# Quantised layer of a four-block network: rounding by the exponent's bits, normalisation on ScalarE, the product with the block scales on GpSimd

## The chip, the cores and the metric

One core of one Trainium2 chip. The metric is the device time of one execution, in microseconds (us); less is better. Engines: TensorE (PE; PEld is its weight load), VectorE (DVE), ScalarE (ACT), GpSimd (POOL), SyncE (SP).

## The reference, cut to what matters

The network has four blocks of attention and feed-forward on x, 128 sequences of 64 tokens of 128 numbers. The change concerns one layer, the feed-forward of the third block: the normalised x and the weight are quantised in blocks of 32 numbers to a grid of six-bit floats, multiplied, and added to x through a gate.

```python
_GRID = jnp.asarray(_build_fp6_e2m3_grid())   # m/8 below 1; (1+m/8)*2**(e-1), e = 1, 2, 3; both signs

def _nearest_on_grid(x, grid):
    idx = jnp.clip(jnp.searchsorted(grid, x), 0, grid.shape[0] - 1)
    idx_lo = jnp.maximum(idx - 1, 0)
    v_hi = grid[idx]
    v_lo = grid[idx_lo]
    return jnp.where(jnp.abs(x - v_lo) <= jnp.abs(x - v_hi), v_lo, v_hi)

def _mx_quantize(t, eps=1e-30):
    rows, K = t.shape
    blocks = t.reshape(rows, K // BLOCK_SIZE, BLOCK_SIZE)
    scales = jnp.maximum(jnp.max(jnp.abs(blocks), axis=-1) / FP6_E2M3_MAX, eps)
    q = _nearest_on_grid(blocks / scales[..., None], _GRID)
    return (q, scales)
...
xq, xs = _mx_quantize(x2)
wq, ws = _mx_quantize(w2)
xd = (xq * xs[..., None]).reshape(x2.shape)
wd = (wq * ws[..., None]).reshape(w2.shape)
out = xd @ wd.T + bias
```

On the grid the step is 1/8 below 2, 1/4 from 2 to 4 and 1/2 from 4 to 7.5; a number half-way goes to the lower neighbour.

## The kernel before, in words

x stays in SBUF for the whole kernel (`k.x`: 128 partitions, 64 tiles of 128 numbers). The layers are functions that run one after the other, each in a block of its own with a program for each engine. The layer here is `quantized_ffn`, from line 2338. It takes the 64 tiles in 16 rounds of T = 4, so one instruction on a round's data has 128 partitions and 512 elements. Two sets of buffers alternate (`p`); the scratch tensors of the quantisation exist once.

The order of work is what the engines' programs say; semaphores hold them together. A call such as `v.wait_ge(*steps.now(r))` waits until a counter has all its counts of round r; `ago(r, 2)` is the same for round r - 2.

VectorE goes by `staggered` (line 119). Round r's `main` (line 2428) does, in this order:
- the statistics of round r + 2: four `bn_stats` (L199) and four `bn_aggr` (L203), into mean and variance;
- the quantisation of round r + 1 (`front`, line 2417, and `quantize`, line 2369). Its sixteen steps: largest absolute value of each block (L2376), scale (L2378), reciprocal (L2380), product with the reciprocal (L2382); then the rounding from L2384 to L2399: the absolute value, two comparisons that find whether it is at least 2 and at least 4, a factor made from them, the product with the factor, rounding to an integer by adding and subtracting 1.5 x 2^23, and the correction of ties; and the product with the scales, in L2400 and L2402, which writes `xd`;
- the normalisation of round r + 2 (`finish`, L210): four instructions of 128 elements, (x - mean) x rstd;
- the residual sum of round r (L2436), which reads the matmul's result from PSUM and adds it, times the gate, to x.

Each step that reads the one before it waits for its semaphore. GpSimd (`every_round`, line 81) does, for round r + 1, variance + eps (L215) and the power -1/2 (L218), both of four elements per partition, and then for round r the sum x + bias (L2449), as soon as round r is normalised. ScalarE copies the transposed `xd` from PSUM to SBUF (L2462). TensorE transposes the four tiles of `xd` (L2476) and multiplies them with the weight (L2481).

Ahead of the rounds the weight goes through `quantize` too, padded to 512 elements, and is transposed (L2469) and copied (L2457). Since `staggered` quantises round 0 between the statistics of rounds 0 and 1, the first rounds have little to overlap with.

Of the kernel before, what the change touches and what calls it, by code (L numbers as in the profile page):

```python
# [2337 lines left out]
def quantized_ffn(k, io):  # L2338
# [5 lines left out]
    STEPS = 16  # L2344
    MAGIC = 1.5 * 2.0 ** 23
    with ExitStack() as ctx:
# [9 lines left out]
        scratch = {n: m.sb(n, [P, NBLK, BLK]) for n in ("y", "a", "t", "u", "f", "q", "d")}  # L2356
# [6 lines left out]
        biased, added = sg("biased"), sg("added")  # L2363
        loaded, w_steps = k.once("weights", 32), k.once("w_quantized", STEPS)
        prep, w_turned, w_copied = k.once("prep_dve", 2), k.once("w_turned", 1), k.once("w_copied", 1)
        block = ctx.enter_context(nc.Block())

        def quantize(v, src, dst, done, r):

            y, a, t, u, f, q, d = (scratch[n][:, :, :] for n in ("y", "a", "t", "u", "f", "q", "d"))  # L2370
            src = src.rearrange("p t (b e) -> p (t b) e", e=BLK)
            dst = dst.rearrange("p t (b e) -> p (t b) e", e=BLK)
# [18 lines left out]
            v.tensor_tensor(y, y, f, ALU.mult).then_inc(done.sem, 1)  # L2391
            v.wait_ge(*done.now(r, 9))
            v.tensor_scalar(q, y, MAGIC, MAGIC, ALU.add, ALU.subtract).then_inc(done.sem, 1)
            v.scalar_tensor_tensor(f, t, 0.25, u, ALU.mult, ALU.add).then_inc(done.sem, 1)
            v.wait_ge(*done.now(r, 11))
            v.tensor_tensor(d, q, y, ALU.subtract).then_inc(done.sem, 1)
            v.tensor_scalar(f, f, 0.125, 0.125, ALU.mult, ALU.subtract).then_inc(done.sem, 1)
            v.wait_ge(*done.now(r, 13))
            v.scalar_tensor_tensor(q, d, 0.5, q, ALU.is_ge, ALU.subtract).then_inc(done.sem, 1)  # L2399
            v.tensor_tensor(f, f, wide(sc), ALU.mult).then_inc(done.sem, 1)  # L2400
            v.wait_ge(*done.now(r, 15))
            v.tensor_tensor(dst, q, f, ALU.mult).then_inc(done.sem, 1)  # L2402
# [7 lines left out]
        def _(v):  # L2410
            opens(v, *norm.opened_by_vector(), steps, added)
# [11 lines left out]
            def next_norm_steps(r, p, step=None):  # L2423
                if step != "finish":
                    norm.statistics(v, r, p)
                if step != "statistics":
                    norm.finish(v, r, p)
# [10 lines left out]
            staggered(v, next_norm_steps, front, main)  # L2438

        @block.gpsimd  # L2440
        def _(g):
            opens(g, norm.eps_added, norm.rstd, biased)
            g.wait_ge(*prep.now(0))

# [7 lines left out]

        @block.scalar
        def _(a):
            opens(a, xT_ready)
# [340 lines left out]
```

## Time and profile before

| | us |
|---|---|
| median of 3 runs | 3076.94 (3072.78 to 3086.07) |
| profiled execution, its own time | 3080.11 |
| its span, first to last instruction | 3078.3 |
| busy in the span: TensorE / VectorE / ScalarE / GpSimd | 2106.8 / 1642.9 / 990.2 / 519.4 |
| the quantised layer in it | 225.6, from 2063.9 to 2289.5 |

The profile is of one execution on the chip. Rows of the timeline give the start of an instruction from the span's start, its duration, the engine, the line and the tensors as out<-in; "x4" means that four of a kind are merged into one row, and a bracket at the end tells how long the engine had been idle and what ended it. Rows of a group give the count, the busy time in all and the mean duration in ns, and behind the bar the idle time before them and what ended it. An instruction's duration includes time in which it was held up after its start.

### The profile page before, as it was taken

What the parts mean: (1) busy time and instruction counts of PE and PEld (TensorE: products, weight loads), DVE (VectorE), ACT (ScalarE), POOL (GpSimd) and SP (SyncE); (2) the same over time, 40 slices, a digit from 0 to 9 for tenths busy, and PEclk for the clock granted to TensorE, in tenths of its full rate; (3) what the DMA queues carried; (4) which work ended last, traced back from release to release, by engine and by line L of the source; (5) the groups of instructions that cost most, each with busy time, mean ns of one, the idle gap of its engine ahead of it and who ended that gap; (6) DMA issues with size and microseconds to landing.
All of it is one profiled execution on the core that took longest, in us unless ns stands there. A gap on an engine that the chain in (4) does not pass through costs nothing. (4 is left out here: it accounts for less than half of the span.)

```text
span 3078.3 us, 48536 instructions
## 1 busy us (share of the span) xinstructions
PE 2106.8 (68%) x16126; PEld 1424.5 (46%) x16126; DVE 1642.9 (53%) x3977; ACT 990.2 (32%) x1463; POOL 519.4 (17%) x686
## 2 busy tenths in 40 slices
PE   3730777566665777769889999972225655699997
PEld 1210444445553444446645555541115555466665
DVE  1310666445554999975355555559975556222220
ACT  2200222222333666644345555440001111133332
POOL 2100000004442001003122212202221212100110
PEclk8655899787876999989999999995556666699999
DMA  4012000230001000000033332310000000000001
GB/s 109 0 18 48 0 0 0 70 101 1 0 0 19 2 0 0 0 4 0 28 98 81 85 85 81 83 42 0 0 5 0 0 0 0 24 0 0 0 0 55
DMA packets 142266, 80.12 MB, mean 26 GB/s; under 512 B 93824, under 2 KB 124848, under 8 KB 142192
## 3 DMA queue, kind: packets, MB, share of 16 engines
q1 hardware_dynamic: 142192, 79.15, 9.8%
q8 instruction: 44, 0.72, 0.1%
q14 instruction: 30, 0.25, 0.0%
HBM read 49.21 MB, written 29.91 MB: 26 GB/s over the span
## 5 line engine op out<-in xcount | busy, mean ns | idle before, releaser
L1818 PEld LDWEIGHTS l3f_out<-l3f_w,l3f_hid 128*128 128x128 f32 x1536 | 196.6, 192 | 76.7 <-issue 76.7
L1761 ACT ACTIVATE l3f_hid<-l3f_hidden,l3f_b 128x512 f32<-128x512 f32 x192 | 131.9, 687 | 212.7 <-PE l3f_hidden L1808 212.7
L1818 PE MATMUL l3f_out<-l3f_w,l3f_hid 128*128 128x128 f32 x1536 | 197.3, 275 | 0.0
L1711 DVE SCALAR_TENSOR_TENSOR all_x<-l3f_out,all_gate,all_x 128x512 f32 (+1 forms) x16 | 12.0, 751 | 292.0 <-PE l3f_out L1818 292.0
L2154 PE MATMUL l2x_ctx<-all_cT,l2x_w_k 128*128 (+1 forms) x1024 | 131.3, 281 | 1.4 <-ACT l2x_kA L2077 1.1
L1808 PE MATMUL l3f_hidden<-l3f_ze,l3f_w 128*128 128x512 f32 x256 | 131.0, 594 | 0.0
L2154 PEld LDWEIGHTS l2x_ctx<-all_cT,l2x_w_k 128*128 128x128 f32 x1024 | 119.1, 191 | 14.2 <-issue 11.7
L2167 PE MATMUL l2x_ctx<-l2x_w_v,l2x_cT 128*64 128x512 f32 x512 | 124.0, 605 | 2.3 <-ACT l2x_kA L2077 1.5
L1948 POOL TENSOR_TENSOR l2x_pos<-l2x_pos,l2x_barred 128x512 f32<-128x512 f32 x64 | 82.7, 1293 | 253.2 <-DMA l2x_pos<-score_by_offset 174.3
L2476 PE MATMUL l2f_turned<-all_ident,l2f_xd 128*128 128x128 f32 x64 | 17.8, 434 | 149.3 <-DVE l2f_xd L2402 149.3
L2146 PE MATMUL l2x_posb<-l2x_w_pos,l2x_zT 128*32 128x380 f32 x1024 | 98.8, 504 | 24.0 <-ACT l2x_zT L233 21.0
L1540 PE MATMUL l1x_scores<-l1x_kb,l1x_qT 64*64 64x512 f32 x512 | 81.3, 708 | 46.5 <-ACT l1x_kb L1443 44.8
L1462 ACT ACTIVATE l1x_pT<-l1x_pt 128x1024 f32<-128x1024 f32 x64 | 65.5, 1024 | 135.5 <-PE l1x_pt L1548 135.5
L2077 ACT ACTIVATE l2x_kA<-l2x_ctx 128x1024 f32<-128x1024 f32 x64 | 65.5, 1024 | 133.8 <-PE l2x_ctx L2154 133.8
L2004 DVE TENSOR_TENSOR l2x_pr<-l2x_sc,l2x_top 128x512 f32<-128x512 f32 x64 | 44.3, 693 | 108.9 <-PE l2x_bank_pt L2186 108.7
L1548 PE MATMUL l1x_pt<-all_ident,l1x_pr 128*128 128x128 f32 x512 | 69.0, 278 | 44.1 <-ACT l1x_pr L1457 44.1
L1998 DVE TENSOR_TENSOR l2x_sc<-l2x_bank_s,l2x_pos 128x512 f32<-128x512 f32 x64 | 44.2, 691 | 101.0 <-PE l2x_bank_s L2178 101.0
L1362 DVE TENSOR_TENSOR l1x_sc<-l1x_scores,l1x_bias 128x1024 f32<-128x1024 f32 x64 | 78.0, 1219 | 23.6 <-PE l1x_scores L1540 23.5
L1056 POOL TENSOR_TENSOR l0r_kb<-l0r_kT,all_by 128x256 f32<-128x256 f32 x128 | 74.5, 618 | 79.2 <-ACT l0r_kT L1141 79.2
L2084 ACT ACTIVATE l2x_cV<-l2x_ctx 128x1024 f32<-128x1024 f32 x64 | 65.5, 1023 | 69.0 <-PE l2x_ctx L2167 69.0
L1548 PEld LDWEIGHTS l1x_pt<-all_ident,l1x_pr 128*128 128x128 f32 x512 | 56.0, 141 | 66.0 <-ACT l1x_pr L1457 48.6
L2476 PEld LDWEIGHTS l2f_turned<-all_ident,l2f_xd 128*128 128x128 f32 x64 | 11.4, 217 | 153.9 <-DVE l2f_xd L2402 137.5
(437 smaller groups left out, 5187.1 us busy)
## 6 DMA issues: line engine op xcount, KB each, us to landing
score_by_offset<-l2x_offset_term SPq DMA_DIRECT2D x64, 380.0 KB, 2.3
l2x_pos<-score_by_offset SPq DMA_DIRECT2D x256, 64.0 KB, 2.0
l0e_w<-in_L_ffn_e_W_dram SPq DMA_DIRECT2D x32, 256.0 KB, 3.0
l_delta<-rows SPq DMA_DIRECT2D x32, 128.0 KB
l0e_wg<-in_L_ffn_e_Wg_dram SPq DMA_DIRECT2D x16, 256.0 KB, 3.6
out_dram<-all_x SPq DMA_DIRECT2D x4, 1024.0 KB, 9.2
l3f_w<-in_L_ffn_w_dram SPq DMA_DIRECT2D x4, 256.0 KB
l1x_bias<-rel_by_query SPq DMA_DIRECT2D x2, 256.0 KB, 4.4
```

The lines of the kernel that those rows point to most:

```text
L1056: last = g.tensor_tensor(kb[p][:, b, :, :], kT[:, b, :].unsqueeze(1).broadcast_to([P, H, SL]), k.by8[:, :].unsqueeze(2).broadcast_to([P, H ...
L1362: v.tensor_tensor(sc[:, :, :], s_bank[:, :].rearrange("p (h s) -> p h s", h=H), bias[:, :, :], ALU.add).then_inc(shifted_in.sem, 1)
L1462: a.activation(pT[:, :, :], pt_bank[:, :].rearrange("p (g q) -> p g q", g=HP), ACT.Identity)\
L1540: last = pe.matmul(s_bank[rows, half * 512:(half + 1) * 512], qT[p][part, b * S:(b + 1) * S], kb[p][part, b, :, :].rearrange("p h s -> p ( ...
L1548: last = pe.transpose(pt_bank[:, g * P:(g + 1) * P], pr[t % 2][:, 2 * g:2 * g + 2, :].rearrange("p h s -> p (h s)"), k.ident[:, :])
L1761: a.activation(hid[n % HB][:, :], hidden_banks[n % HB][:, :], func, bias=b1[:, e, c:c + 1]).then_inc(activated.sem, 1)
L1808: pe.matmul(hidden_banks[n % HB][:, :], w1[src][:, c * P:(c + 1) * P], z_of(src, p)[:, :], start=True, stop=True).then_inc(hidden.sem, 1)
L1818: last = pe.matmul(out_bank[p][:, t * D:(t + 1) * D], hid[o % HB][:, t * P:(t + 1) * P], w2[order[e]][:, c, :], start=(o == 0 and t == 0), ...
L1948: g.tensor_tensor(pos[p][:, t, :, :], pos[p][:, t, :, :], barred[p][:, t, :].unsqueeze(1).broadcast_to([P, H, S]), ALU.add)\
L2146: last = pe.matmul(pos_bank[32 * g:32 * (g + 1), n * 512:n * 512 + ROW // 2], norm.zT[p][:, t * P + G * g:t * P + G * (g + 1)], w_pos[:, 4 ...
L2154: last = pe.matmul(ctx_bank[:, h * P:(h + 1) * P], w_k[:, h, :], tokens(r, t), start=True, stop=True)
L2167: last = pe.matmul(ctx_bank[h2 * S:(h2 + 1) * S, b * 512:(b + 1) * 512], cT[p][:, t * P + b * S:t * P + (b + 1) * S], w_v[:, h2 * 4:h2 * 4 ...
```

## The change

- The rounding takes the exponent of the scaled number y by its bits: e is y AND 0x7F800000, read as a float and at least 1, so e is 1, 2 or 4. Adding 1.5 x 2^20 x e and taking it away again rounds to multiples of e/8. Ahead of that, y is lowered by a tiny part of e, so that ties go down. The quantisation is nine steps now, and ends with q in units of the grid.
- The product of q with the block scales is a function of its own, `rescale`: on GpSimd for the rounds, at the start of `main` and ahead of the bias sum, and on VectorE for the weight. A new counter, `xd_ready`, tells VectorE (which overwrites q and the scales next) and TensorE of it.
- The normalisation is x x rstd + (-mean x rstd), four activations on ScalarE with the scale and the bias from SBUF. GpSimd makes -mean and -mean x rstd behind the power, in two more instructions of four elements. ScalarE does it ahead of the copy of the round before.
- VectorE's `finish` is gone.

```diff
-    STEPS = 16
-    MAGIC = 1.5 * 2.0 ** 23
+    STEPS = 9
+    TO_GRID = 1.5 * 2.0 ** 20
+    BELOW = 0.75 * 2.0 ** -23
+    EXPONENT = 0x7F800000
...
-        def quantize(v, src, dst, done, r):
+        def quantize(v, src, done, r):
...
-            v.tensor_tensor(y, src, wide(inv), ALU.mult).then_inc(done.sem, 1)
+            v.tensor_tensor(y[:, :, :], src, wide(inv), ALU.mult).then_inc(done.sem, 1)
             v.wait_ge(*done.now(r, 4))
-            v.scalar_tensor_tensor(a, y, -1.0, y, ALU.mult, ALU.max).then_inc(done.sem, 1)
+            v.tensor_scalar(e[:, :, :].bitcast(I32), y[:, :, :].bitcast(I32), EXPONENT, None, ALU.bitwise_and)\
+                .then_inc(done.sem, 1)
             v.wait_ge(*done.now(r, 5))
-            v.tensor_scalar(t, a, 2.0, -4.0, ALU.is_ge, ALU.mult).then_inc(done.sem, 1)
-            v.tensor_scalar(u, a, 4.0, -2.0, ALU.is_ge, ALU.mult).then_inc(done.sem, 1)
+            v.tensor_scalar(e[:, :, :], e[:, :, :], 1.0, None, ALU.max).then_inc(done.sem, 1)
+            v.wait_ge(*done.now(r, 6))
+            v.scalar_tensor_tensor(y_low[:, :, :], e[:, :, :], -BELOW, y[:, :, :], ALU.mult, ALU.add)\
+                .then_inc(done.sem, 1)
             v.wait_ge(*done.now(r, 7))
-            v.scalar_tensor_tensor(f, t, 8.0, u, ALU.add, ALU.add).then_inc(done.sem, 1)
+            v.scalar_tensor_tensor(f[:, :, :], e[:, :, :], TO_GRID, y_low[:, :, :], ALU.mult, ALU.add).then_inc(done.sem, 1)
             v.wait_ge(*done.now(r, 8))
...
+            v.scalar_tensor_tensor(q[:, :, :], e[:, :, :], -TO_GRID, f[:, :, :], ALU.mult, ALU.add).then_inc(done.sem, 1)
+
+        def rescale(eng, dst):
+
+            return eng.tensor_tensor(dst.rearrange("p t (b e) -> p (t b) e", e=BLK), q[:, :, :],
+                                     sc[:, :].unsqueeze(2).broadcast_to([P, NBLK, BLK]), ALU.mult)
...
-            quantize(v, raw[:, :, :], w_q[:, :, :], w_steps, 0)
+            quantize(v, raw[:, :, :], w_steps, 0)
+            v.wait_ge(*w_steps.now(0))
+            rescale(v, w_q[:, :, :]).then_inc(w_done.sem, 1)
+            v.wait_ge(*w_done.now(0))
 
             def front(r, p):
                 v.wait_ge(*norm.normed.now(r))
-                v.wait_ge(*turned.ago(r, 2))
-                quantize(v, norm.z[p][:, :, :], xd[p][:, :, :], steps, r)
+                v.wait_ge(*xd_ready.ago(r, 1))
+                quantize(v, norm.z[p][:, :, :], steps, r)
...
             def main(r, p, next_front, next_norm):
-                next_norm("statistics")
+                next_norm()
                 next_front()
-                next_norm("finish")
                 v.wait_ge(*projected.now(r))
                 v.wait_ge(*biased.now(r))
...
-            staggered(v, next_norm_steps, front, main)
+            def statistics(r, p):
+                v.wait_ge(*norm.moments.ago(r, 1))
+                k.paced(v)
+                norm.statistics(v, r, p)
+            staggered(v, statistics, front, main)
 
         @block.gpsimd
...
+            def front(r, p):
+                norm.pool(g, r, p)
+                g.wait_ge(*norm.rstd.now(r))
+                g.tensor_tensor(centre[:, :], norm.mv[p][:, :, 0], minus_one[:, :], ALU.mult).then_inc(centred.sem, 1)
+                g.wait_ge(*centred.now(r))
+                g.tensor_tensor(shift[p][:, :], centre[:, :], norm.rs[p][:, :], ALU.mult).then_inc(shift_ready.sem, 1)
 
             def main(r, p):
-                g.wait_ge(*norm.normed.now(r))
+                g.wait_ge(*turned.ago(r, 2))
+                g.wait_ge(*steps.now(r))
+                rescale(g, xd[p][:, :, :]).then_inc(xd_ready.sem, 1)
                 k.paced(g)
                 xr = k.x[:, bass.ds(r * T, T), :]
                 g.tensor_tensor(xr, xr, bias_gated[:, :].unsqueeze(1).broadcast_to([P, T, D]), ALU.add)\
                     .then_inc(biased.sem, 1)
-            every_round(g, lambda r, p: norm.pool(g, r, p), main)
+            every_round(g, front, main)
 
         @block.scalar
...
-            def front(r, p):
+            def normalise(r, p):
+                a.wait_ge(*shift_ready.now(r))
+                a.wait_ge(*steps.ago(r, 2, 4))
+                k.paced(a)
+                for t in range(T):
+                    a.activation(norm.z[p][:, t, :], k.x[:, r * T + t, :], ACT.Identity,
+                                 bias=shift[p][:, t:t + 1], scale=norm.rs[p][:, t:t + 1]).then_inc(norm.normed.sem, 1)
+
+            def main(r, p):
                 a.wait_ge(*projected.ago(r, 2))
                 a.wait_ge(*turned.now(r))
                 a.activation(xT[p][:, :], q_banks[p][:, :], ACT.Identity).then_inc(xT_ready.sem, 1)
-            every_round(a, front, nothing)
+            every_round(a, normalise, main)
 
         @block.tensor
...
             def main(r, p):
                 pe.wait_ge(*xT_ready.ago(r, 2))
-                pe.wait_ge(*steps.now(r))
+                pe.wait_ge(*xd_ready.now(r))
```

## Rows read from the trace of the kernel before

**Rows 1.** Busy time of each engine in the quantised layer's stretch, with the columns' names.

```profile
core 0: us, PE busy (x) PEld busy (x) DVE busy (x) ACT busy (x) POOL busy (x), PEclk, DMA share, GB/s
2063.90:2289.50 225.60, 51.39 (x193) 40.10 (x193) 207.12 (x482) 9.83 (x17) 43.61 (x48) 0.50 0.00 1
```

**Rows 2.** Groups of instructions, TensorE's transposes of this layer.

```profile
L2476 PE MATMUL l2f_turned<-all_ident,l2f_xd 128*128 128x128 f32 x64 | 17.8, 434 | 149.3 <-DVE l2f_xd L2402 149.3
```

**Rows 3.** Timeline of one round: start, duration, engine, line, operation, out<-in.

```profile
2119.99 0.74 DVE L2436 SCALAR_TENSOR_TENSOR all_x<-l2f_out,all_gate,all_x 128x512 f32 x1
...
2120.65 0.86 DVE L199 BATCH_NORM_STATS2 l2f_st<-all_x 128x6 f32 x4
...
2121.95 0.68 DVE L2376 TENSOR_REDUCE l2f_amax<-l2f_z 128x16 f32<-128x512 f32 x1
2122.11 0.20 POOL L215 TENSOR_TENSOR l2f_ve<-l2f_mv,all_eps 128x4 f32<-128x4 f32 x1 [10.77 <-DVE l2f_mv L203]
...
2123.16 0.69 DVE L2382 TENSOR_TENSOR l2f_y<-l2f_z,l2f_inv 128x512 f32<-128x512 f32 x1
2123.38 1.59 POOL L2449 TENSOR_TENSOR all_x<-all_x,l2f_bias_gated 128x512 f32 x1
2123.88 1.63 DVE L2384 SCALAR_TENSOR_TENSOR l2f_a<-l2f_y 128x512 f32<-128x512 f32 x1
2125.55 0.43 DVE L2386 TENSOR_SCALAR l2f_t<-l2f_a 128x512 f32<-128x512 f32 x1
2125.89 0.42 DVE L2387 TENSOR_SCALAR l2f_u<-l2f_a 128x512 f32<-128x512 f32 x1
2126.35 0.69 DVE L2389 SCALAR_TENSOR_TENSOR l2f_f<-l2f_t,l2f_u 128x512 f32<-128x512 f32 x1
...
2131.25 0.69 DVE L2402 TENSOR_TENSOR l2f_xd<-l2f_q,l2f_f 128x512 f32<-128x512 f32 x1
2131.86 1.11 DVE L210 TENSOR_SCALAR l2f_z<-all_x,l2f_mv,l2f_rs 128x128 f32 x4
...
2132.88 0.75 DVE L2436 SCALAR_TENSOR_TENSOR all_x<-l2f_out,all_gate,all_x 128x512 f32 x1
```

**Rows 4.** Timeline near the layer's end: GpSimd's bias sum beside VectorE.

```profile
2274.88 0.75 DVE L2436 SCALAR_TENSOR_TENSOR all_x<-l2f_out,all_gate,all_x 128x512 f32 x1
2275.15 1.27 POOL L2449 TENSOR_TENSOR all_x<-all_x,l2f_bias_gated 128x512 f32<-128x512 f32 x1 [8.18 <-DVE l2f_z L210]
...
2275.54 0.68 DVE L2376 TENSOR_REDUCE l2f_amax<-l2f_z 128x16 f32<-128x512 f32 x1
```

**Rows 5.** Groups of instructions, forms kept apart: prices from other layers.

```profile
L1056 POOL TENSOR_TENSOR l0r_kb<-l0r_kT,all_by 128x256 f32<-128x256 f32 x128 | 74.5, 618 | 79.2 <-ACT l0r_kT L1141 79.2
...
L2647 ACT ACTIVATE l3x_zw<-l3x_zT,l3x_w_col 128x512 f32<-128x512 f32 x16 | 12.9, 803 | 0.0
...
L1141 ACT ACTIVATE l0r_kT<-l0r_bank_k,l0r_bk 128x128 f32<-128x128 f32 x16 | 5.9, 366 | 27.3 <-PE l0r_bank_k L1171 27.3
```

**Rows 6.** Timeline of the layer's start: the weight's reduction, the first moments, the first power.

```profile
2067.64 0.69 DVE L2376 TENSOR_REDUCE l2f_amax<-l2f_raw 128x16 f32<-128x512 f32 x1
...
2077.62 0.38 DVE L203 BATCH_NORM_AGGREGATE l2f_mv<-l2f_st 128x2 f32<-128x6 f32 x4
...
2078.43 1.02 POOL L218 TENSOR_TENSOR l2f_rs<-l2f_ve,all_minus_half 128x4 f32<-128x4 f32 x1
```

**Rows 7.** Timeline of the layer's tail, from the last product to the last residual sum.

```profile
2283.93 0.69 DVE L2402 TENSOR_TENSOR l2f_xd<-l2f_q,l2f_f 128x512 f32<-128x512 f32 x1
...
2284.76 1.08 PE L2476 MATMUL l2f_turned<-all_ident,l2f_xd 128*128 128x128 f32 x4 [6.76 <-DVE l2f_xd L2402]
2285.94 0.60 ACT L2462 ACTIVATE l2f_xT<-l2f_turned 128x512 f32<-128x512 f32 x1 [10.14 <-PE l2f_turned L2476]
...
2286.68 2.05 PE L2481 MATMUL l2f_out<-l2f_wT,l2f_xT 128*128 128x128 f32 x8 [0.84 <-ACT l2f_xT L2462]
...
2288.77 0.75 DVE L2436 SCALAR_TENSOR_TENSOR all_x<-l2f_out,all_gate,all_x 128x512 f32<-128x512 f32 x1 [3.49 <-PE l2f_out L2481]
```

More of the change, by code:

```diff
@@ L2355, in quantized_ffn @@
         norm = Norm(k, m, None, z_read=k.counter("quantized", STEPS))
-        scratch = {n: m.sb(n, [P, NBLK, BLK]) for n in ("y", "a", "t", "u", "f", "q", "d")}
+        y, y_low, e, f, q = (m.sb(n, [P, NBLK, BLK]) for n in ("y", "y_low", "e", "f", "q"))
+        minus_one = m.sb("minus_one", [P, T])
+        centre = m.sb("centre", [P, T])
+        shift = [m.sb(f"shift{p}", [P, T]) for p in range(2)]
         amax, sc, inv = (m.sb(n, [P, NBLK]) for n in ("amax", "sc", "inv"))
@@ L2363, in quantized_ffn @@
         biased, added = sg("biased"), sg("added")
+        centred, shift_ready = sg("centred"), sg("shift_ready")
         loaded, w_steps = k.once("weights", 32), k.once("w_quantized", STEPS)
+        cleared, w_done, xd_ready = k.once("cleared", 1), k.once("w_rescaled", 1), sg("xd_ready")
         prep, w_turned, w_copied = k.once("prep_dve", 2), k.once("w_turned", 1), k.once("w_copied", 1)
         block = ctx.enter_context(nc.Block())
-        def quantize(v, src, dst, done, r):
-            y, a, t, u, f, q, d = (scratch[n][:, :, :] for n in ("y", "a", "t", "u", "f", "q", "d"))
+        def quantize(v, src, done, r):
             src = src.rearrange("p t (b e) -> p (t b) e", e=BLK)
-            dst = dst.rearrange("p t (b e) -> p (t b) e", e=BLK)
             def wide(x):
@@ L2390, in quantize @@
             v.wait_ge(*done.now(r, 8))
[L2391 to L2402, printed above, removed]
+            v.scalar_tensor_tensor(q[:, :, :], e[:, :, :], -TO_GRID, f[:, :, :], ALU.mult, ALU.add).then_inc(done.sem, 1)
+        def rescale(eng, dst):
+            return eng.tensor_tensor(dst.rearrange("p t (b e) -> p (t b) e", e=BLK), q[:, :, :],
+                                     sc[:, :].unsqueeze(2).broadcast_to([P, NBLK, BLK]), ALU.mult)
@@ L2410, in _ @@
         def _(v):
-            opens(v, *norm.opened_by_vector(), steps, added)
+            opens(v, norm.stats, norm.moments, steps, added)
             v.memset(raw[:, 1:T, :], 0.0).then_inc(prep.sem, 1)
@@ L2415, in _ @@
             v.wait_ge(*prep.now(0))
-            quantize(v, raw[:, :, :], w_q[:, :, :], w_steps, 0)
+            quantize(v, raw[:, :, :], w_steps, 0)
+            v.wait_ge(*w_steps.now(0))
+            rescale(v, w_q[:, :, :]).then_inc(w_done.sem, 1)
+            v.wait_ge(*w_done.now(0))
             def front(r, p):
                 v.wait_ge(*norm.normed.now(r))
-                v.wait_ge(*turned.ago(r, 2))
-                quantize(v, norm.z[p][:, :, :], xd[p][:, :, :], steps, r)
[L2423 to L2427, printed above, removed]
+                v.wait_ge(*xd_ready.ago(r, 1))
+                quantize(v, norm.z[p][:, :, :], steps, r)
             def main(r, p, next_front, next_norm):
-                next_norm("statistics")
+                next_norm()
                 next_front()
-                next_norm("finish")
                 v.wait_ge(*projected.now(r))
@@ L2437, in main @@
                                        k.gate[:, 6:7], xr, ALU.mult, ALU.add).then_inc(added.sem, 1)
-            staggered(v, next_norm_steps, front, main)
+            def statistics(r, p):
[3 more added lines that the diff above has]
+            staggered(v, statistics, front, main)
         @block.gpsimd
         def _(g):
-            opens(g, norm.eps_added, norm.rstd, biased)
+            opens(g, norm.eps_added, norm.rstd, centred, shift_ready, xd_ready, biased)
+            g.memset(minus_one[:, :], -1.0).then_inc(cleared.sem, 1)
             g.wait_ge(*prep.now(0))
+            g.wait_ge(*cleared.now(0))
+            def front(r, p):
[4 more added lines that the diff above has]
+                g.tensor_tensor(shift[p][:, :], centre[:, :], norm.rs[p][:, :], ALU.mult).then_inc(shift_ready.sem, 1)
             def main(r, p):
-                g.wait_ge(*norm.normed.now(r))
+                g.wait_ge(*turned.ago(r, 2))
+                g.wait_ge(*steps.now(r))
+                rescale(g, xd[p][:, :, :]).then_inc(xd_ready.sem, 1)
                 k.paced(g)
@@ L2467, in _ @@
             opens(pe, turned, projected)
-            pe.wait_ge(*w_steps.now(0))
+            pe.wait_ge(*w_done.now(0))
             pe.transpose(q_banks[0][:, 0:P], w_q[:, 0, :], k.ident[:, :]).then_inc(w_turned.sem, 1)
```

2 lines of the change are left out of this document (1 added, 1 removed).

## The prediction

> **What bounds the kernel now.** I read the stretch of the quantised layer first, because the layers of this kernel run one after the other: what this stretch loses, the end loses, unless the next layer gives it back. The layer takes 225.6 us, and VectorE is busy for 207.1 of them, while TensorE has 51.4, ScalarE 9.8 and GpSimd 43.6 [rows 1]. The groups of lines say who waits for whom: TensorE's transposes wait 149.3 us in all for the product that VectorE writes last, at L2402 [rows 2]. The timeline of one round shows VectorE without a gap: the next round's residual sum (L2436) starts 12.89 us after this one's, and each instruction starts as its predecessor ends [rows 3]. TensorE has its low clock all along, 0.50 granted, which is 1.2 of 2.4 GHz [rows 1]; its work lies beside VectorE's, so that costs only in the tail. So the layer is VectorE's list of instructions times 16 rounds, and the change shortens this list.
>
> **One stall in the round** matters for what follows. GpSimd's bias sum (L2449) starts while VectorE's L2382 runs and takes 1.59 us; VectorE's next instruction, L2384, then takes 1.63 us, though it is of the kind that takes 0.69 in L2389 [rows 3]. L2384 ends 0.54 us after L2449: the two engines held each other off, one whole instruction at a time. It isn't so for every pair. At the end of the layer L2449 runs beside a residual sum with one operand in PSUM (0.75 us, nothing lost) and beside the whole of a reduction (0.68 us, nothing lost), and takes 1.27 us itself [rows 4]. So what hurts here is a VectorE instruction with two SBUF tensors.
>
> **The new round on VectorE**, by spacings from start to start [rows 3]. Residual sum to statistics 0.66. Statistics to reduction 1.30. Reduction, scale and reciprocal up to the first product 1.21. That product 0.72 when no one stalls it. The bit mask and the maximum: each is one tensor and a constant, like L2387, 0.46 up to a successor that depends on it; both 0.92. Three instructions with two tensors: 0.72, 0.72 and, ahead of one that doesn't depend on it, 0.61 (as L2402). The sum is 6.86 us instead of 12.89. The normalisation (1.02 from L210 to L2436) and the product with the scales have left the list, and so has the stall, for the reason below.
>
> The trace has no bit mask on a tensor of this size. Its floor is the 0.43 us of L2386, its ceiling the 0.69 of L2389 [rows 3]; I take 0.43, since it has one tensor and a constant as L2386 has. Ceiling for mask and maximum together: 0.26 x 2 x 17 = 9 us.
>
> **What now runs beside it, round r, from the moment E when VectorE goes on behind its ninth step.** GpSimd waits for that step and for nothing else. Its product: as L2449 it is 1.27 us for 512 elements [rows 4], and a product whose second factor is repeated along the innermost axis, as the scales are, took 618 ns for 256 elements, at the same rate [rows 5]. With 0.08 for VectorE's last step to end, and 0.15 to notice the semaphore (0.43 from L203's end to L218's start, less L215's 0.20 and one gap of 0.08 [rows 3, 6]), it ends at E + 1.5. Queued behind it on GpSimd: the bias sum, to E + 2.7, then the normalisation's four small instructions for round r + 2.
> - VectorE meanwhile does the residual sum of r - 1 and the statistics of r + 2 and needs the product's end, a new wait, only at E + 1.96. So the wait costs nothing, with 0.46 to spare. The reduction runs to E + 2.66 without minding the bias sum [rows 4]; the first instruction with two tensors comes at E + 3.2, when GpSimd's long ones are over. That is why the old stall goes.
> - The small instructions: sum and power end 1.45 after the moments (2078.00 to 2079.45, L203 to L218) [rows 6]; two more products of four elements, new, at 0.20 each as L215 [rows 3] plus 0.08 of waiting each. They end near E + 4.6 and meet the mask and the maximum. Each can hold VectorE for at most its own 0.2. I take 0.2 a round; the bounds are 0 and 0.6.
> - ScalarE normalises with four instructions of 128 elements. The trace has 366 ns at that width with one operand per partition, and 803 ns at 512 elements with two [rows 5]. So 1.5 to 3.2 us for the four; I take 2.0, nearer the row of the same width. They end at E + 6.7 (E + 7.9 at worst) and are needed at E + 9.0, the next round's reduction. The copy of round r + 1 is queued behind them and isn't ready to start until E + 9.6. Nothing is late.
> - TensorE: from the product's end to the end of its matmuls 4.1 us (2284.62 to 2288.73) [rows 7]: E + 5.6, needed at E + 7.06. Covered by 1.4 us; without that cover each us too much is a us of every round.
>
> So a round takes 6.86 + 0.2 = 7.06 us.
>
> On GpSimd against VectorE the rows give 1.27 us against 0.69 for the same elements [rows 3, 4]. The Trainium skill ("GPSIMD Engine Reference", Engine selection) speaks against this move: elementwise work belongs on VectorE, GpSimd being about twice as slow. The trace agrees on the prices; by that rule alone the move would be a loss of 0.58 us a round, 9 us. By the list it takes 0.61 off the bound engine and lands under 1.96 us of other work.
>
> **The sum**, in the profile's time. The weights' reduction starts at 2067.64 [rows 6], unchanged. Their quantisation is 4.90 (the items above from the reduction on) + 0.11 (its last step now has a dependent) + 0.72 for the product, still on VectorE: statistics start at 2073.4. Round 0 has nothing to hide behind: statistics 1.30, GpSimd 2.0, ScalarE 2.0, quantisation 4.90: E(0) = 2083.6. Round 1 likewise, since GpSimd takes its small instructions first: statistics 1.30, then 2.0 and 2.0, then 4.90 + 0.2: E(1) = 2094.0. Thirteen rounds of 7.06: E(14) = 2185.8. The last has no statistics to cover the product: 1.5, then 4.90, and 0.4 for the bias sum met by the scale's instruction: E(15) = 2192.6. Then 1.5 for the product and 4.9 for transposes, copy, matmuls and residual sum (2284.62 to 2289.52) [rows 7]: 2199.0. Before it ended at 2289.5. **The gain is 90.5 us.** The next layer's loads follow this end and it starts with everything idle, as before.
>
> The profiled execution took 3080.11 us (span 3078.3), 3.2 above the median of the runs, 3076.94. The gain is taken off the median: **2986 us**. With small products, stalls and both unknowns at their floors the gain is 93.5 (2983.5); with the mask at its ceiling (9), 0.4 more stall in 14 rounds (5.6) and slow normalisations in the two open rounds (2.6) it is 73 (3004). The runs themselves lay from 4 below to 9 above their median. The forecast's own range is 2976 to 3004.
>
> **Rivals.**
> - *The two engines hold each other off after all.* No row shows statistics (L199, L203) beside a long GpSimd instruction. If they are held, VectorE stands from its residual sum's end, E + 0.66, to the bias sum's end, E + 2.7: 2.04 us in 14 rounds, 28.6 us, so 3015. Against it: they read one tensor, as the reduction does, which lost nothing [rows 4]. The Trainium skill ("SBUF — State Buffer", Who interferes with whom) says that an instruction of VectorE with at most one SBUF input, outside its two-port modes, doesn't contend; by it this rival would cost nothing, the trace agrees for the reduction, and no row here shows it for the statistics. Chance 0.18.
> - *The product takes twice as long*, 2.54 us: the reduction waits to E + 2.8 (0.8), and the bias sum then catches the scale's instruction (0.5): 1.3 x 14 = 18 us, 3004. The repeated factor of the nearest row [rows 5] speaks against it. Chance 0.07.
> - *Slower: the product is worked block by block.* Its scale changes every 32 elements, 16 blocks a round. If each block cost 0.6 us, the product would take 9.6 more, of which 0.5 is covered: 9.1 in 14 rounds and 9.6 in the last, 137 us more than forecast: 3123. It decides from about 6.5 us of excess a round, 0.44 a block. Against it: the other layer's product changes its factor 16 times in 0.618 us [rows 5]. Chance 0.03.
> - *The time doesn't arrive*: the layer shortens and the next one starts no sooner or runs slower, about 3077. For it speaks only that layers hand over TensorE's clock; this one leaves it at the low level anyway [rows 1]. Chance 0.02.
>
> **How the numbers follow.** Forecast 0.70, rivals 0.18, 0.07, 0.03 and 0.02. The range runs from 2976, the forecast's floor less the spread of the runs, to 3018, to take in the first rival: it leaves out some 0.05 for the last two and as much of the forecast and its edges, no more than 0.2 in all. A measurement of this kernel can tell about 0.5%, 15 us, from no change: everything but the last two is faster by more. Faster 0.95, same 0.02, slower 0.03.
>
> **What would show it right or wrong.** In the changed kernel residual sums should start 7.0 to 7.3 us apart; the reduction should follow the statistics without a wait for GpSimd or ScalarE; GpSimd's product should take 1.27 us and TensorE's transposes should now wait for it. The mask at 0.43 or 0.69 settles its price. Statistics stretched beyond 0.86 us per four would be the first rival; a reduction idle for GpSimd's product the second; residual sums waiting for L2481's matmuls would mean that the cover of 1.4 us was gone. A layer over 150 us long, or an unchanged one, would make the forecast wrong.

## The result, and the profile after

The changed kernel takes **2984.91 us** (median of 3 runs, 2981.8 to 2990.45) against 3076.94: a ratio of 0.970, with a 95% interval of 0.967 to 0.973. The forecast was 2986.

The profiled execution took 2990.45 us (span 2988.7). These are the busy times of its engines in the quantised layer and in the two layers behind it, with the columns of [rows 1]:

```profile
2066.40:2198.90 132.50, 51.00 (x193) 40.12 (x193) 110.36 (x300) 36.18 (x81) 64.03 (x97) 0.50 0.00 1
2198.90:2566.00 367.10, 208.52 (x1056) 188.29 (x1056) 200.06 (x545) 58.05 (x112) 68.51 (x82) 0.64 0.01 3
2566.00:2988.00 422.00, 366.86 (x2016) 259.95 (x2016) 82.67 (x245) 141.79 (x209) 39.35 (x48) 0.96 0.05 13
```

The layer went from 225.5 us to 132.3, counted from its first load to the end of its last residual sum: 93.2 less. VectorE is still its bound, with 110 of 132 us, and TensorE's clock still stands at 0.50. The two layers behind it took 789.9 us up to the end of the span, 788.8 before, and between 787.7 and 795.7 over all the runs below, so nothing clear of the noise is given back. The profiled executions differ by 89.7 because this layer began 2.5 us later in the second one and the layers behind it were 1.1 longer: the first lies ahead of the change, the second within that scatter. Over all the runs below, in kernels that are the same up to this layer, it began between 2054.3 and 2072.4, while its own length repeats: 132.3 us in both profiled executions of the changed kernel. Small effects are therefore read from the layer's length and the spacing of the residual sums, and the ratios are beside them.

One round of the changed kernel, timeline, to be laid beside [rows 3]:

```profile
2103.36 0.74 DVE L2434 SCALAR_TENSOR_TENSOR all_x<-l2f_out,all_gate,all_x 128x512 f32 x1
2103.52 1.05 POOL L2403 TENSOR_TENSOR l2f_xd<-l2f_q,l2f_sc 128x512 f32<-128x512 f32 x1 [2.66 <-DVE l2f_q L2399]
2104.02 0.86 DVE L199 BATCH_NORM_STATS2 l2f_st<-all_x 128x6 f32 x4
2104.52 1.27 POOL L2462 TENSOR_TENSOR all_x<-all_x,l2f_bias_gated 128x512 f32 x1
...
2105.33 0.69 DVE L2381 TENSOR_REDUCE l2f_amax<-l2f_z 128x16 f32<-128x512 f32 x1
...
2106.03 1.02 POOL L218 TENSOR_TENSOR l2f_rs<-l2f_ve,all_minus_half 128x4 f32<-128x4 f32 x1
2106.05 0.20 DVE L2383 TENSOR_SCALAR l2f_sc<-l2f_amax 128x16 f32<-128x16 f32 x1
...
2106.51 2.05 PE L2502 MATMUL l2f_out<-l2f_wT,l2f_xT 128*128 128x128 f32 x8 [0.78 <-ACT l2f_xT L2483]
2106.57 0.69 DVE L2387 TENSOR_TENSOR l2f_y<-l2f_z,l2f_inv 128x512 f32<-128x512 f32 x1
2107.12 0.20 POOL L2452 TENSOR_TENSOR l2f_centre<-l2f_mv,l2f_minus_one 128x4 f32<-128x4 f32 x1
2107.30 0.43 DVE L2389 TENSOR_SCALAR l2f_e<-l2f_y 128x512 int32<-128x512 int32 x1
2107.40 0.38 POOL L2454 TENSOR_TENSOR l2f_shift<-l2f_centre,l2f_rs 128x4 f32<-128x4 f32 x1
...
2108.08 1.65 ACT L2477 ACTIVATE l2f_z<-all_x,l2f_shift,l2f_rs 128x128 f32 x4 [1.71 <-POOL l2f_shift L2454]
...
2110.28 0.75 DVE L2434 SCALAR_TENSOR_TENSOR all_x<-l2f_out,all_gate,all_x 128x512 f32 x1
```

From residual sum to residual sum it is 6.92 us here and 6.86 in the next round, in turn. GpSimd's two long instructions lie beside the residual sum, the statistics and the reduction, and none of these is longer than in [rows 3, 4] by more than 0.01 us. The residual sum ahead of the last round's quantisation, and the layer's last one:

```profile
2186.05 0.74 DVE L2434 SCALAR_TENSOR_TENSOR all_x<-l2f_out,all_gate,all_x 128x512 f32 x1
2198.06 0.75 DVE L2434 SCALAR_TENSOR_TENSOR all_x<-l2f_out,all_gate,all_x 128x512 f32<-128x512 f32 x1 [4.70 <-PE l2f_out L2502]
```

Groups of the same stretch:

```profile
L2497 PE MATMUL l2f_turned<-all_ident,l2f_xd 128*128 128x128 f32 x64 | 17.8, 434 | 58.1 <-POOL l2f_xd L2403 58.1
...
L2403 POOL TENSOR_TENSOR l2f_xd<-l2f_q,l2f_sc 128x512 f32<-128x512 f32 x16 | 16.8, 1048 | 41.6 <-DVE l2f_q L2399 41.6
...
L2381 DVE TENSOR_REDUCE l2f_amax<-l2f_z 128x16 f32<-128x512 f32 x16 | 10.8, 672 | 6.8 <-ACT l2f_z L2477 6.2 <-POOL l2f_xd L2403 0.6
```

TensorE now waits for GpSimd's product, where it waited for VectorE in [rows 2]. VectorE's reduction, the place where the two new waits are, stands idle for 6.8 us in the whole layer: 6.2 in the two rounds that nothing covers, 0.6 in the last, and nothing in the thirteen between.

### The profile page after: what moved, and what is told of

Its sections match the earlier page's. It is cut to its first block and busy times, and to the rows that moved or that the text cites. A ratio compares the mean times of both kernels' runs of the same rounds, so it can differ in the third digit from the quotient of the medians.

```text
span 2988.7 us, 48544 instructions
## 1 busy us (share of the span) xinstructions
PE 2108.2 (71%) x16126; PEld 1426.6 (48%) x16126; DVE 1546.1 (52%) x3795; ACT 1016.9 (34%) x1527; POOL 539.9 (18%) x735
## 3 DMA queue, kind: packets, MB, share of 16 engines
q1 hardware_dynamic: 142192, 79.15, 10.1%
## 5 line engine op out<-in xcount | busy, mean ns | idle before, releaser
L2154 PEld LDWEIGHTS l2x_ctx<-all_cT,l2x_w_k 128*128 128x128 f32 x1024 | 120.3, 193 | 14.6 <-issue 12.2
L1443 ACT ACTIVATE l1x_kb<-l1x_bank_p,l1x_head_of 128x512 f32<-128x512 f32 x128 | 79.1, 696 | 3.0 <-PE l1x_bank_p L1520 3.0
L1368 DVE TENSOR_TENSOR l1x_pr<-l1x_sc,l1x_top 128x1024 f32<-128x1024 f32 x64 | 78.4, 1225 | 3.2
```

Of the source, the lines that this page charges most:

```text
L1368: v.tensor_tensor(pr[t % 2][:, :, :], sc[:, :, :], top[:, :].unsqueeze(2).broadcast_to([P, H, S]), ALU.subtract)\
L1443: a.activation(kb[p][:, :, j, :], bank_p[:, :].rearrange("p (b s) -> p b s", b=NB), ACT.Identity, scale=head_of_8[:, j:j + 1]).then_inc(kb ...
L2154: last = pe.matmul(ctx_bank[:, h * P:(h + 1) * P], w_k[:, h, :], tokens(r, t), start=True, stop=True)
```

## The experiments

Every ratio is against the kernel before on the same chip (its medians there: 3077.87 for the first four, 3079.92 for the next three, 3075.6 for the three of the last comparison). "Layer" is counted as above, "round" is the spacing of the residual sums.

| run | us, median (range) | ratio, 95% | layer | round |
|---|---|---|---|---|
| bits_alone | 3016.67 (3012.36 to 3026.38) | 0.981 (0.978 to 0.983) | 168.3 | 9.56 |
| normalise_on_vector | 3023.69 (3021.85 to 3025.63) | 0.982 (0.980 to 0.984) | 169.6 | 9.61 |
| product_on_vector | 2993.03 (2990.02 to 2999.13) | 0.972 (0.970 to 0.974) | 142.4 | 7.65 |
| bias_beside_statistics | 3063.94 (3061.02 to 3074.96) | 0.996 (0.994 to 0.997) | 212.1 | 11.96 |
| product_twice | 2996.48 (2988.39 to 2999.78) | 0.973 (0.970 to 0.976) | 143.1 | 7.53 |
| bias_on_the_steps | 2995.87 (2994.11 to 3008.28) | 0.972 (0.969 to 0.975) | 148.2 | 7.97 |
| no_lowering | 2979.96 (2975.72 to 2983.1) | 0.968 (0.965 to 0.970) | 120.1 | 6.17 |
| again | 2985.68 (2979.69 to 2986.4) | 0.9698 (0.9683 to 0.9712) | 132.3 | 6.89 |
| statistics_first | 2974.05 (2969.93 to 2980.48) | 0.9664 (0.9650 to 0.9678) | 123.3 | 6.89 |
| bias_by_tensore | 2965.93 (2963.09 to 2972.75) | 0.9643 (0.9628 to 0.9658) | 115.8 | 6.40 |
| whole_factor | 2985.58 (one run) | | 132.7 | 6.88 |

### The three parts, one at a time

**bits_alone** is the kernel before with the new rounding only; the product with the scales is a tenth step on VectorE:

```diff
-    STEPS = 16
+    STEPS = 10
...
+            v.tensor_scalar(e[:, :, :].bitcast(I32), y[:, :, :].bitcast(I32), EXPONENT, None, ALU.bitwise_and)\
+                .then_inc(done.sem, 1)
...
+            v.tensor_tensor(dst.rearrange("p t (b e) -> p (t b) e", e=BLK), q[:, :, :], wide(sc), ALU.mult)\
+                .then_inc(done.sem, 1)
```

> The kernel before with one part of the change alone: the rounding by the exponent's bits, the product with the scales as a tenth step on VectorE, the normalisation left on VectorE. Theory: the list gives 8.60 us a round, and GpSimd's bias sum still starts during the first product and holds the next instruction for 0.94, so 9.5 us instead of 12.9; the kernel gains 3.35 x 15 + 2.6 = 53 us. Rival (the stall belongs to the removed instruction, the absolute value, and goes with it): 8.6 us a round, a gain of 67 us.

Rounds of 9.56, as the list says with its old stall in it, and 57.2 us out of the layer. The 53 expected counted 15 rounds; each of the 17 quantisations, the weight's among them, is 3.35 us shorter, which makes 57.0. The stall has only moved to another kind of instruction, the mask:

```profile
2120.70 1.59 POOL L2444 TENSOR_TENSOR all_x<-all_x,l2f_bias_gated 128x512 f32 x1
2121.21 1.37 DVE L2384 TENSOR_SCALAR l2f_e<-l2f_y 128x512 int32<-128x512 int32 x1
2122.61 0.43 DVE L2387 TENSOR_SCALAR l2f_e<-l2f_e 128x512 f32<-128x512 f32 x1
```

**product_on_vector** is the changed kernel with the product back on VectorE; GpSimd's bias sum still waits for the ninth step:

```diff
                 quantize(v, norm.z[p][:, :, :], steps, r)
+                v.wait_ge(*steps.now(r))
+                rescale(v, xd[p][:, :, :]).then_inc(xd_ready.sem, 1)
...
-                rescale(g, xd[p][:, :, :]).then_inc(xd_ready.sem, 1)
```

> The changed kernel with one part undone: the product with the block scales is VectorE's last step again, GpSimd keeps the bias sum and the four small instructions. Theory (VectorE's list is the bound, GpSimd's work is hidden): the list grows by one two-tensor instruction of 0.72 us, so a round takes 6.89 + 0.72 = 7.6 us, and the kernel about 15 x 0.72 = 11 us less 0.6 saved in the tail, so 10 us, more than the changed one. Rival (what the product saves on VectorE it costs again by holding VectorE off): a round stays at 6.9 us and the kernel's time does not move.

Rounds of 7.60 and 7.71, and 10.1 us more in the layer: the product's move is worth 0.76 us a round in this place.

**normalise_on_vector** is the changed kernel with the normalisation back on VectorE (`finish` at its old place, GpSimd's two small products and ScalarE's four activations gone):

```diff
-                next_norm()
+                next_norm("statistics")
                 next_front()
+                next_norm("finish")
...
-            every_round(a, normalise, main)
+            every_round(a, front, nothing)
```

> The changed kernel with one part undone: the normalisation is VectorE's four instructions again, behind the quantisation as before. Theory of the list alone: 6.89 + 1.02 = 7.9 us a round, 15 us more than the changed kernel. Theory of the list with the two engines holding each other off: the four instructions now start just as GpSimd starts the product (1.05 us) and then the bias sum (1.27 us), so VectorE stands for about 2.3 us more and a round takes 10.2 us, 50 us more than the changed kernel.

```profile
2122.36 2.81 DVE L210 TENSOR_SCALAR l2f_z<-all_x,l2f_mv,l2f_rs 128x128 f32 x4
2122.52 1.08 POOL L2399 TENSOR_TENSOR l2f_xd<-l2f_q,l2f_sc 128x512 f32<-128x512 f32 x1 [3.60 <-DVE l2f_q L2395]
2123.56 1.26 POOL L2454 TENSOR_TENSOR all_x<-all_x,l2f_bias_gated 128x512 f32 x1
...
2125.09 0.74 DVE L2431 SCALAR_TENSOR_TENSOR all_x<-l2f_out,all_gate,all_x 128x512 f32 x1
```

The normalisation (1.11 us in [rows 3]) takes 2.81 and ends 0.35 us behind the bias sum: a stall of 1.7 us, less than the 2.3 expected, far more than the list alone. The spacings account for the round: 9.56 of bits_alone, less 0.72 for the product, less the 0.94 that the mask no longer stands beside the bias sum, plus 1.70 here, is 9.60; measured 9.61. So the two moves belong together. Read by the layer's length in the order bits, product, normalisation, the steps are worth 57.2, -1.3 and 37.3 us; in the order bits, normalisation, product they are worth 57.2, 25.9 and 10.1. Both add up to 93.2. The product's move on its own is a small loss, because it lands on the normalisation and brings the bias sum with it, so that a longer stall takes the place of the old one; once the normalisation has left VectorE, it lands on the residual sum and the statistics, which don't mind.

### What can lie beside what

**bias_beside_statistics** is the kernel before; GpSimd's bias sum of round r waits for the normalisation of round r + 1, so that it falls beside the residual sum and the statistics:

```diff
-            def main(r, p):
-                g.wait_ge(*norm.normed.now(r))
+            def main(r, p, later=1):
+                g.wait_ge(*norm.normed.now(r + later))
```

> The kernel before with nothing but GpSimd's order changed: the bias sum of round r waits until round r + 1 is normalised, and so runs beside the residual sum and the statistics, which have one SBUF tensor each. Theory (the 1.63 us of L2384 is GpSimd's instruction in the way, and the bias sum costs nothing beside one-tensor instructions): L2384 falls to 0.69, a round to 11.95 us, the kernel gains 13 us. Rival (the bias sum costs VectorE the same wherever it lies): the stall moves to the statistics, a round stays at 12.9 us, no gain.

```profile
2125.93 1.27 POOL L2449 TENSOR_TENSOR all_x<-all_x,l2f_bias_gated 128x512 f32 x1 [9.17 <-DVE l2f_z L210]
2126.22 0.86 DVE L199 BATCH_NORM_STATS2 l2f_st<-all_x 128x6 f32 x4
...
2129.46 0.69 DVE L2384 SCALAR_TENSOR_TENSOR l2f_a<-l2f_y 128x512 f32<-128x512 f32 x1
```

Against [rows 3] the bias sum is 1.27 instead of 1.59, L2384 0.69 instead of 1.63, the statistics 0.86 as before; rounds of 11.96 instead of 12.89, 13.4 us out of the layer. That is the old stall, taken away alone.

**bias_on_the_steps** does the reverse in the changed kernel:

```diff
             def main(r, p):
+                g.wait_ge(*norm.normed.now(r))
...
                     .then_inc(biased.sem, 1)
+                g.wait_ge(*turned.ago(r, 2))
+                g.wait_ge(*steps.now(r))
+                rescale(g, xd[p][:, :, :]).then_inc(xd_ready.sem, 1)
```

> The changed kernel, with GpSimd's bias sum put ahead of the product and released by the normalisation's end instead of coming behind the product: it falls beside the block reduction's successors, that is the scale instruction, the first product of VectorE and the mask, instead of beside the statistics. The amount of work is the same on every engine. Theory (VectorE's instructions with two operands or of the mask's kind are held while GpSimd's tensor_tensor runs, its statistics are not): 0.7 to 1.2 us more a round, rounds near 7.8 us, about 3000 us. Rival (where the bias sum lies makes no difference): rounds of 6.9, 2985 us.

```profile
2122.73 1.26 POOL L2460 TENSOR_TENSOR all_x<-all_x,l2f_bias_gated 128x512 f32 x1
2122.76 1.53 DVE L2392 TENSOR_SCALAR l2f_e<-l2f_e 128x512 f32<-128x512 f32 x1
```

The maximum, 0.43 us elsewhere, is held by the bias sum and ends 0.30 us behind it: 1.1 us in every round (7.97), 15.9 in the layer. The whole times show it less clearly (2994 to 3008). Which instruction is hit was not foreseen: the small products delay the bias sum to the maximum, past the first product and the mask.

The Trainium skill ("SBUF — State Buffer", Who interferes with whom) has the rule for these runs: VectorE and GpSimd share a pair of ports; instructions of VectorE with two SBUF inputs (beside a GpSimd instruction that reads SBUF), and tensor_scalar in its two-port mode, need it too, whoever comes first keeps it for the whole instruction, and one-input instructions outside that mode don't contend. The traces agree: a two-tensor step (L2384 of the kernel before, 1.63 for 0.69), the mask (1.37 for 0.43), the maximum (1.53 for 0.43) and the normalisation L210 (2.81 for 1.11) were held; the statistics (0.86), the reduction (0.69) and the residual sum with its PSUM operand (0.74) were not.

### The room on GpSimd

**product_twice:**

```diff
                 g.wait_ge(*steps.now(r))
+                rescale(g, spare_xd[:, :, :]).then_inc(spared.sem, 1)
                 rescale(g, xd[p][:, :, :]).then_inc(xd_ready.sem, 1)
```

> The changed kernel, with GpSimd's product with the block scales issued twice a round: the first copy goes into a tensor of its own that nobody reads, the second is the real one. GpSimd gets 1.05 us more a round. Theory (the product was off the path with a slack of about 0.5 to 0.75 us: in the changed kernel it ends 1.21 us after the residual sum begins, and the block reduction that it could hold begins at 1.96): the second product ends near 2.3, the reduction is held by about 0.3 us, the bias sum behind it comes out 1.05 later and holds the scale instruction by about 0.4. Rounds of 7.6 us instead of 6.89, about 11 us more in the layer, 2996 us. Rival (GpSimd's time costs nothing as long as its sum stays below a round: 1.05 + 1.05 + 1.27 + 0.8 is 4.2 of 6.89): rounds of 6.9, 2985 us.

```profile
2122.36 0.74 DVE L2435 SCALAR_TENSOR_TENSOR all_x<-l2f_out,all_gate,all_x 128x512 f32 x1
...
2123.52 1.04 POOL L2404 TENSOR_TENSOR l2f_xd<-l2f_q,l2f_sc 128x512 f32<-128x512 f32 x1
...
2124.53 1.27 POOL L2465 TENSOR_TENSOR all_x<-all_x,l2f_bias_gated 128x512 f32 x1
2124.60 0.69 DVE L2382 TENSOR_REDUCE l2f_amax<-l2f_z 128x16 f32<-128x512 f32 x1 [0.20 <-POOL l2f_xd L2404]
...
2125.32 0.51 DVE L2384 TENSOR_SCALAR l2f_sc<-l2f_amax 128x16 f32<-128x16 f32 x1
```

The reduction starts 2.24 us after the residual sum instead of 1.97, and the scale instruction, held by the late bias sum, takes 0.51 instead of 0.20: together the 0.6 us by which the round grew. So by its timeline the product of the changed kernel has about 0.75 us to spare, and the bias sum behind it 0.26 (it ends at 2105.79, the scale instruction starts at 2106.05), although GpSimd is idle for half the layer.

**whole_factor** asks why the product takes 1.05 us and not the bias sum's 1.27:

```diff
-                rescale(g, xd[p][:, :, :]).then_inc(xd_ready.sem, 1)
+                g.tensor_tensor(xd[p][:, :, :].rearrange("p t (b e) -> p (t b) e", e=BLK), q[:, :, :], f[:, :, :],
+                                ALU.mult).then_inc(xd_ready.sem, 1)
```

> The changed kernel, with GpSimd's product taking as its second factor the tensor f, one value for each element, in place of the block scales, each of which it reads for 32 elements on end (the block scales are thereby left out of the result). Everything else is as it was. Theory (a factor that is repeated saves GpSimd the reading): the product takes 1.25 to 1.27 us, as the bias sum does, instead of 1.05; the rounds stay within 0.1 us of 6.89, since it has about 0.75 us before the block reduction. Rival (the product is shorter for another reason, its place in the round or the multiplication): 1.05 us again.

```profile
L2459 POOL TENSOR_TENSOR l2f_xd<-l2f_q,l2f_f 128x512 f32<-128x512 f32 x16 | 20.2, 1265 | 35.7 <-DVE l2f_q L2399 35.7
```

1265 ns with a whole second factor, 1048 with the repeated one, in the same place; the rounds stay at 6.88. With this price the bias sum ends where the scale instruction starts (at 2108.35 in one round), and that takes 0.18: the 0.26 us of room are used up, and the rounds lose nothing yet.

### What bounds the changed kernel

**no_lowering** takes one step out of VectorE's list:

```diff
-            v.scalar_tensor_tensor(y_low[:, :, :], e[:, :, :], -BELOW, y[:, :, :], ALU.mult, ALU.add)\
-                .then_inc(done.sem, 1)
...
-            v.scalar_tensor_tensor(f[:, :, :], e[:, :, :], TO_GRID, y_low[:, :, :], ALU.mult, ALU.add).then_inc(done.sem, 1)
+            v.scalar_tensor_tensor(f[:, :, :], e[:, :, :], TO_GRID, y[:, :, :], ALU.mult, ALU.add).then_inc(done.sem, 1)
```

> The changed kernel without the step of the rounding that lowers the value a little so that ties go down (ties then go to even, so the quantised values can differ from the reference's in ties): VectorE has 0.72 us less to do in a round, nothing else moves. Theory (VectorE's list alone sets the round): rounds of 6.17 us, 11.5 us less in the layer, about 2973 us. Rival (the chain over GpSimd, TensorE and ScalarE is next, and takes over at once): rounds that stay above 6.5 us, and waits of VectorE on TensorE's sum or on ScalarE's normalisation that are not there now.

Its residual sums, three on end:

```profile
2098.43 0.74 DVE L2430 SCALAR_TENSOR_TENSOR all_x<-l2f_out,all_gate,all_x 128x512 f32 x1
2104.56 0.74 DVE L2430 SCALAR_TENSOR_TENSOR all_x<-l2f_out,all_gate,all_x 128x512 f32 x1
2110.77 0.74 DVE L2430 SCALAR_TENSOR_TENSOR all_x<-l2f_out,all_gate,all_x 128x512 f32 x1
```

Rounds of 6.17 in the mean (6.13 and 6.21 in turn), and 12.2 us out of the layer: 0.72 for 16 rounds and for the weight. The list alone sets the round, and the chain over GpSimd, TensorE and ScalarE isn't the next bound yet.

**again**, **statistics_first** and **bias_by_tensore** were timed together.

> The changed kernel itself once more, on the chip on which the two kernels beside it run, so that they have a time to be set against: 2985 us, rounds of 6.89 us.

It came out at 2985.68 us, with rounds of 6.89 and a layer of 132.3. **statistics_first** changes the order at the start:

```diff
+            statistics(0, 0)
+            statistics(1, 1)
             v.memset(raw[:, 1:T, :], 0.0).then_inc(prep.sem, 1)
...
-            a.wait_ge(*w_turned.now(0))
-            a.activation(wT[:, :], q_banks[0][:, 0:P], ACT.Identity).then_inc(w_copied.sem, 1)
...
+            normalise(0, 0)
+            normalise(1, 1)
+            a.wait_ge(*w_turned.now(0))
+            a.activation(wT[:, :], q_banks[0][:, 0:P], ACT.Identity).then_inc(w_copied.sem, 1)
```

> The changed kernel with the statistics of the first two rounds, and what GpSimd and ScalarE make of them, issued ahead of the quantisation of the weights instead of behind it. In the changed kernel VectorE's first reduction waits 3.86 us for ScalarE's first normalisation and the second one 2.34. Theory (these waits are a start that nothing covers; the weights' quantisation can cover it): both waits go, the layer becomes about 9 us shorter, the rounds stay at 6.89, about 2976 us. Rival (the first rounds wait for something else, the weights' transposition or the loads): under 3 us of it arrives, 2982 us or more.

The layer is 9.0 us shorter, rounds unchanged; the reduction's waits for ScalarE (6.2 us) are gone, and so are the statistics' own time in round 0 and part of the wait for the weight's load. 11.6 us less than the changed kernel on that chip, and the intervals of the ratios don't touch. The 2.6 us beyond the layer's 9.0 are not accounted for; where the layer begins varies by more.

**bias_by_tensore** adds to that (the tensor e now holds the exponent's value times the grid's constant, so that the last step of the rounding is a plain difference):

```diff
+                pe.matmul(out_banks[p][:, :], k.ident[:, :], bias[:, :].unsqueeze(1).broadcast_to([P, T, D]),
+                          start=True, stop=False)
...
-                                     start=True, stop=True)
+                                     start=False, stop=(t == T - 1))
...
-            v.scalar_tensor_tensor(q[:, :, :], e[:, :, :], -TO_GRID, f[:, :, :], ALU.mult, ALU.add).then_inc(done.sem, 1)
+        def from_grid(eng):
+            return eng.tensor_tensor(q[:, :, :], f[:, :, :], e[:, :, :], ALU.subtract)
...
+                from_grid(g).then_inc(gridded.sem, 1)
+                g.wait_ge(*gridded.now(r))
                 rescale(g, xd[p][:, :, :]).then_inc(xd_ready.sem, 1)
-                g.tensor_tensor(xr, xr, bias_gated[:, :].unsqueeze(1).broadcast_to([P, T, D]), ALU.add)\
-                    .then_inc(biased.sem, 1)
```

> The kernel with the statistics first, with the bias added by TensorE into the sums (one product more a round, with the identity), so that GpSimd has no bias sum, and with the last step of the rounding, which takes the grid's constant off, given to GpSimd in the time that is left (1.05 to 1.27 us there by its two other large instructions); the residual sum of a round comes two statistics later. Theory (VectorE's list sets the round, and GpSimd has room as long as nothing waits for it): the list is 0.72 us shorter, rounds of 6.1 to 6.3 us, 10 to 11 us less than with the statistics first alone, 2965 us. Rival (GpSimd's chain of subtraction, product and the small instructions for the next round is now as long as the round, or its subtraction holds VectorE's reduction and products): rounds of 6.7 us or more, no gain against the statistics first alone.

```profile
L2402 POOL TENSOR_TENSOR l2f_q<-l2f_f,l2f_e 128x512 f32<-128x512 f32 x16 | 20.2, 1265 | 38.7 <-DVE l2f_f L2398 38.7
...
L2384 DVE TENSOR_SCALAR l2f_sc<-l2f_amax 128x16 f32<-128x16 f32 x17 | 3.0, 176 | 3.6 <-POOL l2f_xd L2406 2.0
```

The two waits that make up the 2.0, from the timeline:

```profile
2081.56 0.17 DVE L2384 TENSOR_SCALAR l2f_sc<-l2f_amax 128x16 f32<-128x16 f32 x1 [0.70 <-POOL l2f_xd L2406]
2171.03 0.17 DVE L2384 TENSOR_SCALAR l2f_sc<-l2f_amax 128x16 f32<-128x16 f32 x1 [1.28 <-POOL l2f_xd L2406]
```

Rounds of 6.40, and 7.5 us out of the layer where 10 to 11 were expected. So neither side had it whole: the subtraction left VectorE's list, but 0.2 us a round came back in small gaps. GpSimd's product is not what they wait for: both waits for it lie outside the steady rounds, in the second round and the last. In the steady rounds it is 0.80 us from the reduction to the scale instruction, 0.69 to 0.72 in the changed kernel, and 2.07 from the rounding's last step by way of the statistics to the residual sum, against 1.92 for the same two spacings there (0.61 and 1.31). That is the 0.2 us; the profile names no other engine for it, and its cause stays open. At 2965.93 us it is the fastest version found, 0.964 of the kernel before.

## Why the prediction was right

- **The list.** 6.86 us was the sum, 6.89 the mean spacing. Every item of it is in the new timeline, within 0.03 us of its old duration, and no_lowering shows that one item less is its spacing less.
- **The stall of 0.2 a round** is the term that was mis-sized: the round is 0.03 above the list. The small instructions of GpSimd do meet the mask and the maximum, but it is GpSimd that waits: L2454 takes 0.38 instead of 0.20, and the mask beside it 0.43. VectorE loses a little elsewhere: in every second round the power (L218) starts 0.01 to 0.03 us ahead of the scale instruction, and that takes 0.20; in the others the scale instruction is first and takes 0.17. Thirteen rounds of 0.17 are 2.2 of the 2.7 us by which the layer's gain, 93.2, passed the 90.5.
- **What is held** was put too narrowly, as "a VectorE instruction with two SBUF tensors". The mask, the maximum and the normalisation have one tensor each and were held in bits_alone, bias_on_the_steps and normalise_on_vector; the scale instruction was in product_twice. So the first instruction that the bias sum can reach is the scale instruction, 2.69 us after VectorE goes on, and not the product at 3.2. The bias sum ends 0.26 ahead of it, and at the price forecast for the product it would have ended just there, as in whole_factor: the margin of half a us that the prediction saw was not there, and the stall went whole by little.
- **The mask** is 427 ns in its group: the floor was right.
- **The product** takes 1.05 us, not 1.27, and ends 1.21 us after VectorE goes on, not 1.5. The row for it was there: 618 ns for 256 elements [rows 5]. I doubled it; with the 0.20 us that four elements take (L215 [rows 3]) taken off first, it gives 0.20 + 2 x 0.42 = 1.04. That is worth 0.2 us at the tail, and nothing in a round.
- **ScalarE's four** take 1.65 us, not 2.0: 482 ns each, overlapping. The Trainium skill ("ScalarE: Activation LUTs", What ACT_TABLE_LOAD costs) has the figures for it: 186 ns, 0.833 ns per element, 93 for each operand per partition, 93 of overlap. For these four that makes an estimate of 1.64 us, and the trace agrees (1.65). In the rounds it doesn't matter: they end 6.4 us after VectorE goes on and are needed at 8.9.
- **The cover of TensorE's chain** was 1.4 us and is 1.7: the matmuls end at 2108.56, the residual sum that needs them starts at 2110.28.
- **The start and the end.** With the layer's later start of 2.5 taken off, E(0) came at 2083.7 (2083.6 forecast), E(1) at 2094.0 (2094.0), E(14) at 2183.6 (2185.8), the end at 2196.3 (2199.0). The open rounds at the start came out as worked in their sums, not in their terms. In round 0 the statistics took 1.39 (1.30 forecast), GpSimd up to ScalarE's start 2.19 (2.0), ScalarE up to the reduction 1.67 (2.0), the quantisation 4.93 (4.90): that they cancel to 0.02 us is luck. The difference grows in the thirteen rounds between and in the tail.
- **The ends of the range** don't add up to the tenth. No stall (14 x 0.2) and ScalarE at 1.5 (2 x 0.5) alone make a gain of 94.3, not 93.5, and two slow normalisations cost 2.4, not 2.6. Neither moves an end by much more than 1 us.
- **The rivals.** The engines holding each other off during the statistics (0.18) fell: L199 takes 0.86 us beside either long instruction. But its mechanism is real and was one step away: normalise_on_vector has it, at 1.7 us a round. The product at twice the time (0.07) fell, and product_twice puts 2.09 us of product at 0.64 us a round, where I had reckoned 1.3 for 2.54: the mechanism was right, both waits came. The block by block price (0.03) fell at 1.05 us for the whole product. That the time doesn't arrive (0.02) fell with the layers behind, which kept their lengths to about 1 us.
- **The rule against the move** (GpSimd is about twice as slow) was near on the price (1.27 against 0.69 for the bias sum, 1.05 against 0.69 for the product) and wrong on the worth: by it the product's move costs 9 us, measured it brings 10.1. Without the normalisation's move it costs 1.3; there the rule has the right sign.

## What to carry to other kernels

Where one engine's list sets the round, write the list as start-to-start spacings and subtract what leaves it; here that held to 0.03 us. Before work goes to GpSimd, look at what VectorE runs in that window: in these traces one-input statistics, reductions and sums from PSUM could lie beside it, two-tensor steps and fast one-tensor steps (mask, maximum, normalisation) couldn't, so where the work lands counts for more than how long it takes. Judge a small effect by the length of its own stage when the stages ahead vary from run to run.

## What was not expected

- A product on GpSimd whose second factor is repeated 32 times on end takes 1.05 us for 512 elements, one with a whole factor 1.27.
- When a four-element instruction of GpSimd meets a long one of VectorE that has already begun, the short one waits, up to its neighbour's end (0.20 becomes 0.38 here), and VectorE loses next to nothing (the mask beside it takes 0.43 here and 0.45 in product_twice).
- Moving the product alone, after the rounding, makes the layer longer (168.3 to 169.6), although it takes 0.7 us off the list that bounds it.
